# First layer's attention: three single-pass products in place of each f32 product, query tiles in pairs, output product per head

### What does this kernel compute?

```python
# x is 1 x 1024 tokens x 256
mod = silu(L0_c) @ L0_wmod        # shifts, scales and gates of the layer
ga = (2 * (ga >= 0) - 1) * maximum(abs(ga), 0.25)
h = layernorm(x) * (1 + ca) + sa
x = x + ga * attn(h)

def attn(h):                      # 16 heads of 128
    q, k, v = h @ w_q + b_q, h @ w_k + b_k, h @ w_v + b_v
    logits = einsum('bthd,bThd->bhtT', q, k) * 128 ** -0.5
    logits = logits - 1e10 * (1 - causal_mask)
    weights = softmax(logits)
    return einsum('bhtT,bThd->bthd', weights, v) @ w_o + b_o
```

### What was edited?

Every f32 product of the attention except the transposes becomes three float32r passes (high x high, high x rest, rest x high): scores, values, the projection of v (now two heads side by side, 256 columns) and the output product. For this ScalarE writes the rounded (high) part of every operand and VectorE, or GpSimd for weights, then writes the rest (the difference). That holds for q, k, v, the transposed probabilities and the attention output; before, one engine copied each of these once. The values of two query tiles are multiplied together, up to 256 columns wide, in two halves in successive steps. The probabilities are no longer scaled by the inverse row sums; the output product of each pair of tiles is made right after its values, for one head, and VectorE multiplies it by the inverse sums and adds it to x. The gate is multiplied into the output weights by GpSimd, and the bias of v goes through the output weights once, ahead of the loop. All 128 steps are unrolled. The transposes, the mask product and the projections of q and k are as before. The probabilities are in `ht`, the output weights in the arena, and they are loaded earlier.

The diff is cut; removed lines of the old attention are left out, since they stand in the kernel above.

```diff
--- before
+++ after
@@ -263,6 +264,7 @@
             sp.dma_start(core.x[:], A["x"]).then_inc(core.s_x, 16)
             sp.dma_start(core.wmod[:], A["wmod0"]).then_inc(core.s_wmod, 16)
             core.load_early(sp, A, 0)
+            sp.dma_start(core.arena[:, 0:16 * D], A["l0_wo"].rearrange("p h d -> p (h d)")).then_inc(core.wo_in, 16)
             mod.load_next(sp, A)
...
     nc = core.nc
     HEADS, HD = 16, 128
+    STEPS = HEADS * TILES
+    DUOS = STEPS // 2
+    PER = TILES // 2
     SCALE = float(np.float32(HD) ** np.float32(-0.5))
+    PASSES = ((0, 0), (0, 1), (1, 0))
     x, ht, ps = core.x, core.ht, core.ps
+    chunks = [(causal_blocks(u % TILES) + 3) // 4 for u in range(STEPS)]
+    before = [sum(chunks[:u]) for u in range(STEPS + 1)]
+    PLAN = {0: (0, "k1"), 1: (0, "q1"), 2: (0, "v1"), 3: (1, "k0"), 4: (1, "q0"), 5: (0, "v2"), 6: (0, "v3"),
+            8: (1, "k1"), 9: (1, "q1"), 10: (2, "k0"), 11: (2, "q0"), 14: (2, "v0")}
+    groups = [(0, "k0"), (0, "q0"), (0, "v0")]
+    group_at = {}
+    w_uses = [(-1, "group", 0), (-1, "group", 2)]
+    for u in range(STEPS + 3):
+        if u < STEPS:
+            if u % 16 in PLAN:
+                b, what = PLAN[u % 16]
+                if u // 16 * 2 + b < HEADS:
+                    group_at[u] = len(groups)
+                    w_uses.append((u, "group", len(groups)))
+                    groups.append((u // 16 * 2 + b, what))
+        if u >= 4 and u % 2 == 0:
+            w_uses.append((u, "out", (u - 4) // 2))
+    number = {g: n for n, g in enumerate(groups)}
...
     with ExitStack() as ctx:
...
+        bv_wide = core.xn[:].rearrange("p a b -> p (a b)").rearrange("p (h d) -> p h d", h=HEADS)
+        h_part = [core.sb(f"h_part{m}", [P, KT, TOKENS], F32R, ctx) for m in range(2)]
+        qk_part = [[core.sb(f"qk_part{b}{m}", [P, 2, KT, HD], F32R, ctx) for m in range(2)] for b in range(2)]
+        wv_part = [core.sb(f"wv_part{m}", [P, KT, 2 * HD], F32R, ctx) for m in range(2)]
+        wo_part = [[core.sb(f"wo_part{b}{m}", [P, D], F32R, ctx) for m in range(2)] for b in range(2)]
+        q = [[core.sb(f"q{b}{m}", [P, TOKENS], F32R, ctx) for m in range(2)] for b in range(2)]
+        k = [[core.sb(f"k{b}{m}", [P, TOKENS], F32R, ctx) for m in range(2)] for b in range(2)]
...
-        V = ps[:, 6, :]
+        V = ps[:, 6, 0:2 * P]
         W = ps[:, 7, :]
-        def bank(n):
-            return V if isinstance(n, int) and n < NF and (NF - 1 - n) % 2 == 1 else W
+        def group_bank(n):
+            return T[0] if n == 1 else W
+        block = ctx.enter_context(nc.Block(no_gpsimd_drain=True))
...
+            sp.dma_start(bias_v[:], A["l0_bv"]).then_inc(bias_in, 16)
+            sp.dma_start(bo, A["l0_bo"].to_broadcast([P, D])).then_inc(bias_in, 16)
+            for p in range(HEADS // 2 - 1):
+                sp.wait_ge(qk_rest, 2 * p + 1)
+                sp.dma_start(raw[0][:], A["l0_wqk"][2 * p + 2]).then_inc(raw_in[0], 16)
+                sp.wait_ge(wv_rest, p + 1)
+                sp.dma_start(raw_v, A["l0_wv"][p + 1].rearrange("p (k n) -> p k n", k=KT)).then_inc(raw_v_in, 16)
+                sp.wait_ge(qk_rest, 2 * p + 2)
+                sp.dma_start(raw[1][:], A["l0_wqk"][2 * p + 3]).then_inc(raw_in[1], 16)
+            sp.wait_ge(wo_rest, HEADS)
             core.load_arena(sp, A, 0)
...
+            def group(u, n):
+                h, what = groups[n]
+                c = int(what[1])
+                bank = group_bank(n)
+                if n != 1:
+                    bank_free(u, "group", n)
+                if what[0] == "v":
+                    pe.wait_ge(wv_rest, h // 2 + 1)
+                    pe.wait_ge(h_rest, c // 2 + 1)
+                    for j in range(2):
+                        t = (2 * c + j) * P
+                        for mh, mw in PASSES:
+                            for kk in range(KT):
+                                last = pe.matmul(bank[:, j * 2 * HD:(j + 1) * 2 * HD], h_part[mh][:, kk, t:t + P],
+                                                 wv_part[mw][:, kk, :], start=(mh + mw + kk == 0),
+                                                 stop=(mh == 1 and kk == KT - 1))
                 else:
+                    pe.wait_ge(qk_rest, h + 1)
+                    pe.wait_ge(h_rest, c + 1)
+                    for mw, mh in PASSES:
...
+            def scores(u):
+                h, i = u // TILES, u % TILES
+                b = h % 2
+                if u >= 2:
+                    pe.wait_ge(exped, u - 1)
+                if i % 4 == 0:
+                    pe.wait_ge(group_kept, number[h, f"q{i // 4}"] + 1)
                 n = causal_blocks(i) * P
+                for mq, mk in PASSES:
+                    for c in range(0, n, BANK):
+                        e = min(n, c + BANK)
+                        pe.matmul(S[u % 2][:, c:e], q[b][mq][:, i * P:i * P + P], k[b][mk][:, c:e],
+                                  start=(mq + mk == 0), stop=(mq == 1 and e < n))
+                pe.matmul(S[u % 2][:, n - P:n], core.ident_bf[:], core.causal_bf[:], start=False,
                           stop=True).then_inc(scored, 1)
...
+            def turn(u):
+                i = u % TILES
+                pe.wait_ge(exped, u + 1)
+                for c in range(chunks[u]):
+                    at = before[u] + c
+                    if at >= 2:
+                        pe.wait_ge(turned_kept, at - 1)
                     for j in range(4 * c, min(4 * c + 4, causal_blocks(i))):
+                        last = pe.transpose(T[at % 2][:, j % 4 * P:j % 4 * P + P], probs[:, u % 2, j * P:j * P + P],
                                             core.ident[:])
...
+            def values(d, half):
+                h, a = d // PER, d % PER
+                if half == 0:
+                    if d == 0:
+                        pe.wait_ge(bo_added, 1)
+                    else:
+                        pe.wait_ge(att_kept, d)
+                    pe.wait_ge(turned_kept, before[2 * d + 1] + 1)
+                    pe.wait_ge(group_kept, v_number(h, a // 2) + 1)
+                else:
+                    pe.wait_ge(turned_kept, before[2 * d + 2])
+                    pe.wait_ge(group_kept, v_number(h, a) + 1)
+                for j in range((a + 1) * half, (a + 1) * (half + 1)):
+                    at = P if j == 2 * a + 1 else 0
+                    for mv, mp in PASSES:
+                        last = pe.matmul(V[:, at:], v[h % 3][mv][:, j, :], pt[d % 2][mp][:, j, at:],
+                                         start=(j + mv + mp == 0), stop=(mv == 1 and j == 2 * a + 1))
+                if half == 1:
+                    last.then_inc(valued, 1)
+            def out(u, d):
+                h = d // PER
+                pe.wait_ge(att_kept, d + 1)
+                pe.wait_ge(wo_rest, h + 1)
+                bank_free(u, "out", d)
+                for j in range(2):
+                    for ma, mw in PASSES:
+                        last = pe.matmul(W[:, j * D:(j + 1) * D], att[d % 2][ma][:, j * P:j * P + P],
+                                         wo_part[h % 2][mw][:], start=(ma + mw == 0), stop=(ma == 1))
                 last.then_inc(outed, 1)
+            def constants(heads):
+                for h in heads:
+                    last = pe.matmul(ps[:, 6, 0:D], bv_wide[:, h, :], wo[:, h, :], start=(h == 0), stop=(h == HEADS - 1))
+                return last
+            pe.wait_ge(core.wo_in, 16)
+            pe.wait_ge(bv_spread, 1)
+            constants(range(0, 6))
+            group(-1, 0)
+            group(-1, 1)
+            constants(range(6, HEADS)).then_inc(constant, 1)
+            scores(0)
+            group(-1, 2)
+            for u in range(STEPS + 3):
+                if u + 1 < STEPS:
+                    scores(u + 1)
+                if u in group_at:
+                    group(u, group_at[u])
+                if u < STEPS:
+                    turn(u)
+                if u >= 2 and u % 2 == 0 and u // 2 - 1 < DUOS:
+                    values(u // 2 - 1, 0)
+                if u >= 3 and u % 2 == 1 and (u - 3) // 2 < DUOS:
+                    values((u - 3) // 2, 1)
+                if u >= 4 and u % 2 == 0:
+                    out(u, (u - 4) // 2)
+            pe.wait_ge(turned_kept, before[STEPS])
+            for i in range(TILES):
+                norm.turn(pe, i, T)
...
+            def split_qk(h):
+                b = h % 2
+                if h < 2:
+                    act.wait_ge(core.early_in, 16)
+                else:
+                    act.wait_ge(raw_in[b], 16 * (h // 2))
+                    act.wait_ge(group_kept, number[h - 2, "q1"] + 1)
+                act.activation(wq[b][:, 0:KT * HD + 1], raw[b][:, 0:KT * HD + 1], ACT.Copy,
+                               scale=SCALE).then_inc(q_scaled, 1)
+                act.activation(wq[b][:, KT * HD + 1:KT * HD + 2], raw[b][:, KT * HD + 1:KT * HD + 2],
+                               ACT.Copy).then_inc(q_scaled, 1)
```

(206 more changed lines are left out.)

304 lines of the change are left out of this document (86 added, 218 removed).

### What did one profiled run look like?

One profiled execution on the slowest core, in us unless ns is written; L12 is line 12 of the kernel. 1 busy time (PEld: TensorE's weight loads), 2 busy tenths in 40 slices (PEclk: granted clock), 3 DMA queues, 4 the chain that ended last, 5 costly groups with the idle time before them and its releaser, 6 DMA issues. The chain is left out here.

```text
span 1716.5 us, 23749 instructions
## 1 busy us (share of the span) xinstructions
PE 1462.5 (85%) x8010; PEld 1124.0 (65%) x8010; DVE 1014.4 (59%) x2194; ACT 549.4 (32%) x1252; POOL 221.3 (13%) x341
## 2 busy tenths in 40 slices
PE   6999999999999828508999999998989899898126
PEld 4788887888878617404777777776876466686014
DVE  3676666666672531164878868777244367443795
ACT  3333333333320102104344444443022366422401
POOL 1000000000000061362111111112000000000120
PEclk9999999999999775758999999999989999899657
DMA  4000000000000314502000000000110200001000
GB/s 176 12 19 9 9 18 9 18 9 18 0 20 1 144 35 153 189 14 71 22 7 14 14 1 22 1 1 24 69 56 1 83 1 1 13 1 25 0 0 25
DMA packets 17196, 56.11 MB, mean 33 GB/s; under 512 B 3947, under 2 KB 7867, under 8 KB 15969
## 3 DMA queue, kind: packets, MB, share of 16 engines
q1 hardware_dynamic: 10976, 47.96, 8.2%
q0 software_dynamic: 3840, 5.14, 0.9%
q10 hardware_dynamic: 2304, 2.10, 0.4%
HBM read 51.10 MB, written 9.44 MB: 35 GB/s over the span
## 5 line engine op out<-in xcount | busy, mean ns | idle before, releaser
L555 ACT ACTIVATE arena<-acc,nmax 128x128 f32<-128x128 f32 (+7 forms) x128 | 94.9, 742 | 280.0 <-DVE nmax L632 260.0
L477 PE MATMUL acc<-arena,v 128*128 128x128 f32 x1152 | 149.3, 275 | 0.0
L632 DVE TENSOR_REDUCE nmax<-acc 128x1 f32<-128x128 f32 (+7 forms) x128 | 96.8, 756 | 85.8 <-PE acc L456 84.2
L477 PEld LDWEIGHTS acc<-arena,v 128*128 128x128 f32 x1152 | 143.1, 192 | 5.0 <-issue 0.2
L455 PE MATMUL acc<-kt,arena 128*128 128x512 f32 (+3 forms) x384 | 145.2, 487 | 0.0
L180 ACT ACTIVATE ht<-acc,modc 128x128 f32<-128x128 f32 x128 | 49.8, 454 | 273.3 <-PE acc L170 273.0
L1422 PE MATMUL acc<-v,xn 128*128 128x256 f32 x576 | 134.8, 379 | 0.3 <-ACT o L1527 0.3
L1520 ACT ACTIVATE arena<-acc,nmax 128x256 f32<-128x256 f32 (+7 forms) x128 | 94.4, 740 | 107.8 <-DVE nmax L1639 107.2
L1422 PEld LDWEIGHTS acc<-v,xn 128*128 128x128 f32 x576 | 108.1, 190 | 15.8 <-ACT o L1527 0.5
L1392 PE MATMUL acc<-k,wmod 128*128 128x512 f32 (+3 forms) x288 | 109.0, 499 | 4.3 <-ACT arena L1520 2.4
L1639 DVE TENSOR_REDUCE nmax<-acc 128x1 f32<-128x256 f32 (+7 forms) x128 | 94.9, 754 | 28.1 <-PE acc L1393 21.7
(11 more groups left out here) (334 smaller groups left out, 2856.3 us busy)
## 6 DMA issues: line engine op xcount, KB each, us to landing
wexp<-in_l_wexp SPq DMA_DIRECT2D x16, 768.0 KB, 4.9
wmod<-in_wmod SPq DMA_DIRECT2D x4, 1536.0 KB, 7.6
early<-in_l_wqkv SPq DMA_DIRECT2D x14, 385.0 KB, 3.1
wo<-in_l_wo SPq DMA_DIRECT2D x2, 2048.0 KB, 8.2
arena<-in_arena SPq DMA_DIRECT2D x1, 3072.0 KB, 12.2
arena<-in_arena SPq DMA_DIRECT2D x1, 2310.0 KB, 8.5
slots_in<-zero SPq DMA_DIRECT2D x4, 512.0 KB, 13.1
rows<-slots_in ACTq DMA_DIRECT2D x16, 128.0 KB, 2.1
```

The lines of the kernel that those rows point to most:

```text
L477: last = pe.matmul(V[:, (i % 4) * P:(i % 4) * P + P], v[b][:, j, :], probs_t[:, s % 2, j, :], start=(j == 0), stop=(j == causal_blocks(i) ...
L555: act.activation(probs[:, s % 2, 0:n], S[s % 2][:, 0:n], ACT.Exp, bias=nmax[:, s % 2:s % 2 + 1], accum_out=rsum[:, s % 2:s % 2 + 1]).then_ ...
L632: dve.tensor_reduce(nmax[:, s % 2:s % 2 + 1], S[s % 2][:, 0:n], AX_X, ALU.max, negate=True).then_inc(maxed, 1)
```

### How long did it take before?

| | us |
|---|---|
| median of 3 runs | 1723.95 (1722.47 to 1725.98) |
| the profiled execution | 1718.12 |
| its span | 1716.5, mean granted TensorE clock 0.914 |
| TensorE busy | 1462.5 (85%), 8010 matmuls |
| VectorE busy | 1014.4 (59%) |
| ScalarE busy | 549.4 (32%) |
| GpSimd busy | 221.3 (13%) |

### What was predicted before the run?

The prediction took a ring of waits between VectorE and ScalarE as the bound: 4.4 us per step, about 566 us over 128 steps, attention ending near 617 instead of 571 us; 1724 + 43 gives about 1767 us, range 1705 to 1805.

### Faster or slower?

The edit cost 3.5% of the run time.

The changed kernel takes 1781.81 us (median of 4 runs, 1780.47 to 1788.21) against 1723.7 us (median of 4 runs): the recorded ratio is 1.0347, with a 95% interval of 1.0321 to 1.0373, and the quotient of the two medians is 1.034. The profiled execution has a span of 1778.7 us, 62.2 us more than before.

What follows compares the result with a forecast made beforehand.

Steps and rivals of the forecast that it cites:

- a slower kernel: Whole program: 1767 us predicted, with chances of 0.78 for slower, 0.04 for the same and 0.18 for faster.
- a chain with VectorE: First attention, each step: maximum, exponential, high parts, rests, additions follow one another across ScalarE and VectorE; 4.4 us per step.
- The length of the chain: Attention loop: maximum, exponential, sum readout, copies, additions or attention rest, and hand-overs take 4.4 us per step, about 566 us over 128.
- 31.4 us per head instead of 33: TensorE in the first attention: a head's products fall from about 33 to 31.4 us, as three passes save little.
- 0.137 us for a pass of 256 columns: TensorE in the first attention: estimated price of one float32r pass of 256 columns, used to count a head's products.
- about 85% busy: First attention: TensorE falls to about 85% busy while VectorE and ScalarE wait for each other.
- TensorE alone would end 20 to 30 us earlier: First attention: by TensorE's work alone, 16 heads would end some 20 to 30 us earlier.
- the start: First attention: the loop of steps starts near 43 us.
- the drain: End of the first attention: some 10 us after the loop, so the attention ends near 617 us instead of 571.
- The other side: First attention: engines overlap more, the ring stays under TensorE's 31.4 us per head, about 1700 us; chance of faster 0.18.

### Why the forecast of a slower kernel was right

**Main cause: the order of ScalarE's work closes a chain with VectorE.** The prediction said that maximum, exponential, high parts, rests and additions follow one another across the two engines. They do: in the changed kernel ScalarE waited 138.3 of 300 us for maxima and VectorE 103.8 us for ScalarE's high parts. Moving ScalarE's exponential of step u+1 behind its copies of step u, with the same instructions, brought the kernel from 1781.8 to 1731.9 us, 49.9 of the 58.1 us that the change had cost (1723.7 to 1781.8), the 127 steps from 566.0 to 511.9 us, and ScalarE's wait for maxima from 267.2 us to 1.5. The waits point at both moved copies, that of the transposed tiles and that of the projection group, which frees the bank that TensorE's output product needs; their shares were not measured apart. The Trainium skill, in "TensorE: Matmul & The Clock Gate", section "Architectural detail: the array is 16× 32×32, not 1× 128×128", says of the queues that "ACT/DVE are strict FIFO". The trace agrees: tiles that were transposed by 322.78 us were copied from 324.86 us, behind an exponential that waited for its maximum until 323.86 (2.63 us of idle time).

**The length of the chain.** It was forecast as 4.4 us per step, 566 us over the steps. Measured: 4.46 us over 127 steps, 566.0 us. That the sum agrees so closely is in part luck, as its terms are rougher. The two engines are not strictly one after the other: their busy times add up to 608.1 us (331.0 and 277.1), 42.1 more than the steps took. And without VectorE's rest of the transposed probabilities, and the pass that reads it, a step was only 0.31 us shorter although VectorE had 0.66 us less work; the other half became waits for the output product and for the high part of the attention.

**TensorE.** Its work was forecast at 31.4 us per head instead of 33. With ScalarE's copies ahead of the exponentials, where its clock is 1.00, it was busy 482.7 us over the steps, 30.2 us per head. The estimated 0.137 us for a pass of 256 columns was too high for the output product: its six passes began 0.71 us before the next group (319.55 to 320.26 us), 0.118 each. That it would not set the time is shown by the scores in one pass instead of three: 1781.7 us against 1781.8, although 53.4 us of its busy time were gone. Its share in the steps was forecast at about 85% busy and measured at 88%.

**That TensorE alone would end 20 to 30 us earlier** was never reached. With the order mended TensorE is busy 94% of the steps, yet the kernel takes 1731.9 us, 0.8% more than before by the recorded ratio. The stage then ends at 579.4 us against 572.3: the first maximum comes 5.9 us later (46.8 against 40.9), and 29.2 us of idle time are left in the steps. Another 5.4 us of the profiled execution's excess lie in the unchanged rest of the program (1149.6 against 1144.2 us; 1143.8 in the changed kernel), and their cause stays open.

**The mis-sized terms are the start and, above all, the drain (the work behind the last maximum).** The prediction allowed the loop to start near 43 us and some 10 us behind it. The first maximum came at 45.5 us, and 23.4 us passed between the last one and the end of the stage: the last three steps, the statistics and eight turns of the next norm, at a mean clock of 0.78. The stage ended at 634.9 us, not near 617, and the time came out at 1781.8 us instead of 1767, inside the range of 1705 to 1805. A slip in the sum adds to the miss: 43, 566 and 10 make 619, which is 48 us more than the 571 from which it counted and not 43; the sum so done gives 1772 us.

**The other side**, enough overlap of the two engines for TensorE to set the time (about 1700 us), did not come: from 150 to 450 us ScalarE waited 46% of the time for VectorE's maxima, and VectorE 35% for ScalarE's high parts.

### What carries over to other kernels?

Before work is moved from a saturated engine to two that look half idle, write down the order in which each of the two takes its instructions and follow one step around: if each waits once per step for the other, the period comes near the sum of their work, not the larger. Busy shares don't show this (331.0 and 277.1 of 566.0 us here, 58% and 49%, which add up to 107%); long waits that point at each other do, where the third engine is idle at the same time. Before the change ScalarE waited for maxima as long (260.0 us against 267.2), and it cost nothing, as TensorE was idle for only 2.0 us. The cheap cure is order: on the engine in the middle, put the work that is ready ahead of the work that needs the other engine's newest result, here worth 50 us without a changed instruction.

### What did the runs show of the hardware?

An idle time of TensorE can cost twice. In the changed kernel the same wait of 2.35 us came seven times, once in 16 steps: for the one PSUM bank that projection groups and output products share. Stretches (busy times of PE, PEld, DVE, ACT and POOL, granted clock, DMA share, GB/s) behind one such wait and around another, and the six output matmuls behind the two and behind a shorter wait:

```profile
116.60:120.10 3.50, 3.49 (x32) 3.45 (x32) 2.48 (x7) 1.39 (x5) 0.00 (x0) 1.00 0.19 68
...
328.00:330.70 2.70, 0.35 (x4) 0.17 (x3) 0.92 (x3) 2.62 (x6) 2.17 (x4) 1.00 0.09 18
330.70:334.20 3.50, 3.50 (x19) 3.50 (x19) 2.05 (x6) 0.91 (x3) 0.00 (x0) 0.52 0.22 66
```

```profile
116.61 0.95 PE L533 MATMUL acc<-wo_part,att 128*128 128x256 f32 x6 [2.35 <-DVE v L735]
...
312.61 0.95 PE L533 MATMUL acc<-wo_part,att 128*128 128x256 f32 x6 [0.98 <-DVE k L741]
...
330.69 1.46 PE L533 MATMUL acc<-wo_part,att 128*128 128x256 f32 x6 [2.35 <-DVE v L735]
```

Behind the wait that ended at 330.69 us the granted clock was 0.52, close to the lower level of 1.2 GHz, for 3.5 us, and the six matmuls took 1.46 us instead of 0.95. But behind the same wait that ended at 116.61 us the clock stayed at 1.00 and they took 0.95. Of the seven, four were followed by a clock of 0.51 to 0.55 and matmuls of 1.46 to 1.62 us, and three by a clock of 1.00 and 0.95 us. So the length of the wait alone does not decide it, and no run here shows what does. After 0.98 us of idle time they took 0.95. The Trainium skill, in "TensorE: Matmul & The Clock Gate", section "HAM oscillation — how this bites in real kernels", describes a kernel in which every such wait is followed by throttled matmuls. Four of the seven waits here agree, and three do not. Over the steps TensorE was busy for 495.7 us, where the kernel with ScalarE's copies ahead of its exponentials, whose mean clock was 1.00, needs 482.7 for the same matmuls.

In the kernel before, a float32r pass of 512 columns began every 0.243 us (six in 1.46 us), and one f32 instruction of 128 columns 0.111 us (14 in 1.56 us), of which a product takes two. With three passes and rests TensorE's work in this stage fell by only about 6%, from about 516 us (458.9 in the steps and 57 for the eight output tiles at 7.1 us) to 482.7, against 87.3 us of added copies on ScalarE for the transposed probabilities alone.
